# Recurrent stage: the bias of each norm carried as a constant per output channel

**Trace summary.** One profiled execution on the slowest core, in us unless ns is written; L12 is line 12 of the kernel. 1 busy time (PEld: TensorE's weight loads), 2 busy tenths in 40 slices (PEclk: granted clock), 3 DMA queues, 4 the chain that ended last, 5 costly groups with the idle time before them and its releaser, 6 DMA issues. The chain is left out here.

```text
span 592.7 us, 8058 instructions; the slowest of 8 cores (574.1 to 592.7 us)
## 1 busy us (share of the span) xinstructions
PE 526.3 (89%) x2630; PEld 345.9 (58%) x2630; DVE 406.9 (69%) x789; ACT 335.2 (57%) x630; POOL 177.4 (30%) x215
## 2 busy tenths in 40 slices
PE   7978999999877798879778999969999999998987
PEld 5734633333322145558456788748766866766975
DVE  2766597656862517968798877667877877877725
ACT  3302153445647858635456455567779778877453
POOL 5001102142351428542665566571211301000000
PEclk9867697559989969979999999999999999999999
DMA  4243061000200136039754320030001003000000
GB/s 116 90 136 82 24 152 52 9 11 3 69 15 2 62 112 226 1 89 232 267 173 133 123 91 1 1 116 19 0 6 54 1 4 91 0 1 0 2 2 9
DMA packets 27925, 38.15 MB, mean 64 GB/s; under 512 B 6466, under 2 KB 17840, under 8 KB 27440
## 3 DMA queue, kind: packets, MB, share of 16 engines
q1 hardware_dynamic: 27148, 36.59, 21.4%
q10 hardware_dynamic: 736, 1.05, 0.6%
HBM read 33.85 MB, written 2.49 MB: 61 GB/s over the span
## 5 line engine op out<-in xcount | busy, mean ns | idle before, releaser
L917 ACT ACTIVATE pt<-psum 128x1024 f32<-128x1024 f32 (+3 forms) x96 | 76.3, 811 | 104.7 <-PE psum L779 103.9
L1024 DVE TENSOR_REDUCE part_max<-psum 128x1 f32<-128x512 f32 (+3 forms) x152 | 91.8, 658 | 35.7 <-PE psum L762 27.6
L759 PE MATMUL psum<-ka,qa 72*128 72x512 bf16 (+3 forms) x192 | 68.3, 411 | 5.7 <-DMA ka<-rows_k 4.4
L708 POOL TENSOR_SCALAR_AFFINE_SELECT pt<-pt 128x256 f32<-128x256 f32 x64 | 25.9, 408 | 131.8 <-ACT pt L917 131.3
L976 ACT ACTIVATE va_g<-psum 128x512 f32<-128x512 f32 x66 | 39.5, 598 | 38.1 <-PE psum L856 35.8
L854 PE MATMUL psum<-h_hi,moe_hi 128*128 128x512 f32 x132 | 54.4, 412 | 2.9 <-ACT va_g L976 2.9
L779 PE MATMUL psum<-qa,ka 75*128 75x512 bf16 (+3 forms) x192 | 54.3, 377 | 2.9 <-DMA qa<-neg_t 1.9
L796 PE MATMUL psum<-pt,va_g 128*32 128x512 f32 (+3 forms) x384 | 50.9, 612 | 3.0 <-POOL pt L708 3.0
L127 PE MATMUL psum<-ident,centre 128*128 128x128 f32 x362 | 49.7, 297 | 4.0 <-DVE identb L292 4.0
L855 PE MATMUL psum<-h_hi,moe_lo 128*128 128x512 f32 x132 | 52.9, 401 | 0.0
L856 PE MATMUL psum<-h_lo,moe_hi 128*128 128x512 f32 x132 | 52.1, 395 | 0.0
(11 more groups left out here) (308 smaller groups left out, 1116.5 us busy)
## 6 DMA issues: line engine op xcount, KB each, us to landing
qa<-comb_rows SPq DMA_DIRECT2D x32, 256.0 KB, 4.9
ka<-comb_rows SPq DMA_DIRECT2D x32, 256.0 KB, 4.7
moe_raw<-in_moe_w SPq DMA_DIRECT2D x33, 192.0 KB, 3.6
wt_c<-in_channel_w SPq DMA_DIRECT2D x4, 512.0 KB, 3.7
qa<-rows_q SPq DMA_DIRECT2D x9, 192.0 KB
ka<-rows_k SPq DMA_DIRECT2D x9, 192.0 KB
part_od<-acc SPq DMA_DIRECT2D x16, 64.0 KB, 2.1
wmod<-in_L_wmod ACTq DMA_DIRECT2D x2, 384.0 KB, 7.8
```

Source lines behind the costliest of these rows:

```text
L759: mm = pe.matmul(bank[:, nk * h:nk * (h + 1)], qa[0:ROWS, g, h0 + h, chunk(i, P)], ka[0:ROWS, g, h0 + h, k0:k0 + nk], start=True, stop=Tru ...
L917: act.activation(pt[:, u % 4, :, 0:n], score_bank[u % 2][:, :, 0:n], ACT.Exp, scale=SCALE)\
L1024: dve.tensor_reduce(part_max[:, h0:h0 + heads, slot], bank_of("fill", f)[:, 0:heads * nk].rearrange("p (h n) -> p h n", h=heads), AX_X, AL ...
```

**Timings so far.**

| what | value |
|---|---|
| time, median of 3 executions | 590.94 us (590.08 to 621.96) |
| profiled execution: its own time | 594.44 us |
| profiled execution: span of the slowest core | 592.7 us (cores: 574.1 to 592.7) |
| PE busy | 526.3 us, 89% of the span |
| DVE busy | 406.9 us, 69% |
| ACT busy | 335.2 us, 57% |
| POOL busy | 177.4 us, 30% |
| granted PE clock of the slowest core | 0.922 over the span, 1.00 from 430 us on |
| stretch 430 to 530 us (100 us of full bodies) | PE 93.5, DVE 77.5, ACT 79.5, POOL 12.7 us busy |

**Computes.**

```python
for l in range(L):                                   # L = 4, C = 128 channels, T = 1024 tokens here
    h = layernorm(x, ln1_w[l], ln1_b[l])             # (x - mean) * rstd * w + b
    hh = time_shift(h)
    xk = h * tmk[l] + hh * (1 - tmk[l])              # xv and xr in the same way
    k, v = xk @ Wk[l].T, xv @ Wv[l].T
    sr = sigmoid(xr @ Wr[l].T)
    x = x + (sr * wkv(time_decay[l], time_first[l], k, v)) @ Wo[l].T
    h = layernorm(x, ln2_w[l], ln2_b[l])
    hh = time_shift(h)
    xk = h * cmk[l] + hh * (1 - cmk[l])
    xr = h * cmr[l] + hh * (1 - cmr[l])
    kf = square(relu(xk @ Wck[l].T))                 # 512 hidden channels
    x = x + sigmoid(xr @ Wcr[l].T) * (kf @ Wcv[l].T)
```

**Modification.** The bias is no longer added to the normalised rows. Column 0 of `hp_time` and `hp_channel`, the token in front of the sequence, holds minus the bias in place of zero. The bias reaches values, receptance, the 512 hidden channels and the gate as a constant per output channel: ten products with one column (`shifts`) write 7 columns of PSUM bank 7, ACT copies them to `consts` once per layer, and the activations that read those products take them as their bias. The keys carry no constant. Changed in the last unit too: `h_mid` gets no bias, `nought` holds minus the bias. The waits are renumbered.

```diff
+        consts = m.sb("consts", [P, 2, 7])
...
+                    if l:
+                        pool.wait_ge(r_psum, 4 * l - 3)
+                    pool.tensor_scalar(hp_time[:, 0:1], vec(LN1B, 2 * l), -1.0, None, ALU.mult).then_inc(a_kept, 1)
...
+                    if l:
+                        pool.wait_ge(cr_psum, 4 * l - 3)
+                        pool.wait_ge(mixed_k, 4 * l - 3)
+                    pool.tensor_scalar(hp_channel[:, 0:1], vec(LN2B, 2 * l), -1.0, None, ALU.mult).then_inc(cr_kept, 1)
...
                 def keys(u, q):
-                    pe.wait_ge(h_time, 2 * u + q + 1)
+                    pe.wait_ge(G.ln.scaled, ln_time(u, q) + 1)
...
+                def shifts(l):
+
+                    pe.wait_ge(a_kept, 7 * (l + 1))
+                    pe.wait_ge(c_in, 16 * (l + 1))
+                    pe.wait_ge(cr_kept, 3 * (l + 1))
+                    if l >= 2:
+                        pe.wait_ge(const_kept, l - 1)
+                    at, time, channel = CQ + 8 * (l % 2), vec(LN1B, 2 * l), vec(LN2B, 2 * l)
+                    into = [banks[:, 7, at + k:at + k + 1] for k in range(7)]
+                    for k, first in enumerate((V_HERE, R_HERE)):
+                        pe.matmul(into[k], wt_a[l % 2][:, first, :], time, start=True, stop=False, skip_group_check=True)
+                        pe.matmul(into[k], wt_a[l % 2][:, first + 1, :], time, start=False, stop=True, skip_group_check=True)
+                    for j in range(4):
+                        pe.matmul(into[2 + j], wt_c[l % 2][:, WCK + j, :], channel, start=True, stop=True, skip_group_check=True)
+                    pe.matmul(into[6], wt_c[l % 2][:, WCR_HERE, :], channel, start=True, stop=False, skip_group_check=True)
+                    pe.matmul(into[6], wt_c[l % 2][:, WCR_BEFORE, :], channel, start=False, stop=True, skip_group_check=True)\
+                        .then_inc(const_psum, 1)
+
                 def values(u, q):
                     wt = wt_a[u // 2 % 2]
+                    if q:
+                        pe.wait_ge(const_kept, u // 2 + 1)
...
                         down(p, 1, 3)
+                    if u % 2 and u + 1 < UNITS:
+                        shifts((u + 1) // 2)
...
                 keys(0, 1)
+                shifts(0)
                 in_centre(2)
...
-                    act.copy(v_s[:, chunk(q, CQ)], bank[6 + q]).then_inc(v_kept, 1)
+                    act.activation(v_s[:, chunk(q, CQ)], bank[6 + q], ACT.Identity, bias=shift(u, 0)).then_inc(v_kept, 1)
+
+                def shift(u, k):
+                    return consts[:, u // 2 % 2, k:k + 1]
+
+                def keep_shifts(l):
+                    act.wait_ge(const_psum, l + 1)
+                    act.copy(consts[:, l % 2, :], banks[:, 7, CQ + 8 * (l % 2):CQ + 8 * (l % 2) + 7]).then_inc(const_kept, 1)
+                    act.wait_ge(const_kept, l + 1)
...
-                    act.activation(rl[:, j, :], bank[6 + j % 2], ACT.Relu).then_inc(relu_done, 1)
+                    act.activation(rl[:, j, :], bank[6 + j % 2], ACT.Relu, bias=shift(u, 2 + j)).then_inc(relu_done, 1)
...
-                    act.activation(gates[:, 0:2, :], banks[:, at:at + 2, 0:CQ], ACT.Sigmoid).then_inc(time_sig, 1)
+                    act.activation(gates[:, 0:2, :], banks[:, at:at + 2, 0:CQ], ACT.Sigmoid, bias=shift(u, 1)).then_inc(time_sig, 1)
...
                     rstd(ln_time(u, 1), 1)
+                    if u % 2 == 0:
+                        keep_shifts(u // 2)
...
                 square(ln_in(3), 1)
+                keep_shifts(0)
                 keep_v(0, 0)
...
-                def time_bias(u, q):
-                    if u < UNITS:
-                        dve.wait_ge(G.ln.scaled, ln_time(u, q) + 1)
-                        dve.tensor_scalar(here(hp_time, u, q), here(hp_time, u, q), vec(LN1B, u), None, ALU.add).then_inc(h_time, 1)
-
...
-                def channel_bias(u, q):
-                    dve.wait_ge(G.ln.scaled, ln_channel(u, q) + 1)
-                    dve.tensor_scalar(here(hp_channel, u, q), here(hp_channel, u, q), vec(LN2B, u), None, ALU.add)\
-                        .then_inc(c_step, 1)
...
-                    link(dve.tensor_scalar(h_mid[:, :], h_mid[:, :], vec(LN2B, OWN_UNIT), None, ALU.add))
-
                     link(dve.copy_predicated(h_mid[:, 0:1], G.own[:, 0:1], nought[:, :]))
```

More of the change, by code:

```diff
@@ L1258, in stage_rwkv @@
         start = mem.sem("rw_start")
-        h_time = mem.sem("rw_h_time")
+        const_psum, const_kept = mem.sem("rw_const_psum"), mem.sem("rw_const_kept")
         c_step = mem.sem("rw_c_step")
@@ L1370, in _ @@
                 for l in range(1, LAYERS):
-                    sp.wait_ge(a_kept, 6 * l)
+                    sp.wait_ge(a_kept, 7 * l)
                     load_time_weights(l)
-                    sp.wait_ge(cr_kept, 2 * l)
+                    sp.wait_ge(cr_kept, 3 * l)
                     load_gate_weights(l)
@@ L1412, in gate_weights @@
                         .then_inc(cr_kept, 1)
-                for tile in (r_own, rw_own, x_own, nought):
+                    if l:
+                        pool.wait_ge(cr_psum, 4 * l - 3)
+                        pool.wait_ge(mixed_k, 4 * l - 3)
+                    pool.tensor_scalar(hp_channel[:, 0:1], vec(LN2B, 2 * l), -1.0, None, ALU.mult).then_inc(cr_kept, 1)
+                for tile in (r_own, rw_own, x_own):
                     pool.memset(tile[:, :], 0.0).then_inc(own_nought, 1)
+                pool.tensor_scalar(nought[:, :], vec(LN2B, OWN_UNIT), -1.0, None, ALU.mult).then_inc(own_nought, 1)
                 pool.wait_ge(start, 1)
@@ L1452, in keys @@
                 def keys(u, q):
-                    pe.wait_ge(h_time, 2 * u + q + 1)
+                    pe.wait_ge(G.ln.scaled, ln_time(u, q) + 1)
                     if q == 0:
-                        pe.wait_ge(a_kept, 6 * (u // 2 + 1))
+                        pe.wait_ge(a_kept, 7 * (u // 2 + 1))
                     wt = wt_a[u // 2 % 2]
@@ L1505, in gate @@
                     if u < OWN_UNIT:
-                        pe.wait_ge(c_step, 4 * u + 2 * q + 1)
+                        pe.wait_ge(G.ln.scaled, ln_channel(u, q) + 1)
                         now, last = here(hp_channel, u, q), before(hp_channel, u, q)
@@ L1511, in gate @@
                     if q == 0:
-                        pe.wait_ge(cr_kept, 2 * (u // 2 + 1))
+                        pe.wait_ge(cr_kept, 3 * (u // 2 + 1))
                     pe.wait_ge(G.ln.rstd, ln_channel(u, q) + 1)
@@ L1701, in inverse @@
                     if u == 0:
-                        act.wait_ge(start, 9)
+                        act.wait_ge(start, 7)
                     act.wait_ge(wkv_act, after_act(u, f"log_{q}"))
@@ L1721, in time_sigmoid @@
                     at = 0 if u else 4
-                    act.activation(gates[:, 0:2, :], banks[:, at:at + 2, 0:CQ], ACT.Sigmoid).then_inc(time_sig, 1)
+                    act.activation(gates[:, 0:2, :], banks[:, at:at + 2, 0:CQ], ACT.Sigmoid, bias=shift(u, 1)).then_inc(time_sig, 1)
                 def channel_sigmoid(u, n):
                     act.wait_ge(cr_psum, min(2 * u + 2, 2 * OWN_UNIT + 1))
-                    act.activation(gates[:, 2:2 + n, :], banks[:, 2:2 + n, 0:CQ], ACT.Sigmoid).then_inc(sig_done, 1)
+                    act.activation(gates[:, 2:2 + n, :], banks[:, 2:2 + n, 0:CQ], ACT.Sigmoid, bias=shift(u, 6))\
+                        .then_inc(sig_done, 1)
                 def last_experts():
@@ L1859, in time_scale, with channel_diff @@
                         ln_scale(dve, G, ln_time(u, q), here(hp_time, u, q), vec(LN1W, u), q, CQ)
-                def time_bias(u, q):
-                    if u < UNITS:
-                        dve.wait_ge(G.ln.scaled, ln_time(u, q) + 1)
-                        dve.tensor_scalar(here(hp_time, u, q), here(hp_time, u, q), vec(LN1B, u), None, ALU.add).then_inc(h_time, 1)
                 def channel_scale(u, q):
                     ln_scale(dve, G, ln_channel(u, q), here(hp_channel, u, q), vec(LN2W, u), q, CQ)
-                def channel_bias(u, q):
+                def channel_diff(u, q):
                     dve.wait_ge(G.ln.scaled, ln_channel(u, q) + 1)
-                    dve.tensor_scalar(here(hp_channel, u, q), here(hp_channel, u, q), vec(LN2B, u), None, ALU.add)\
-                        .then_inc(c_step, 1)
-                def channel_diff(u, q):
-                    dve.wait_ge(c_step, 4 * u + 2 * q + 1)
+                    if q == 0 and u % 2 == 0:
+                        dve.wait_ge(cr_kept, 3 * (u // 2 + 1))
                     if u:
@@ L1881, in channel_mix @@
                 def channel_mix(u, q):
-                    dve.wait_ge(c_step, 4 * u + 2 * q + 2)
+                    dve.wait_ge(c_step, 2 * u + q + 1)
                     dve.scalar_tensor_tensor(mix_c[:, q, :], diff_c[:, q, :], vec(CMK, u), before(hp_channel, u, q),
@@ L2078, in body @@
                     time_scale(u, 0)
-                    time_bias(u, 0)
```

(10 more changed lines are left out.)

**Forecast.** The prediction took the recurrent stage as bound by a chain alternating between PE and ACT. Its terms, 5.0 + 0.6 + 2.6 - 0.8 = 7.4 us slower, gave 598.3 us, with a range of 594.0 to 601.5 us.

**Effect.** Change in run time: +3.0%.

The changed kernel took 609.32 us (median of 4 executions, 604.8 to 613.73) against 590.51 us for the kernel before, a ratio of 1.0304 with a 95% interval of 1.0264 to 1.0343. A second set of executions on another occasion gave 604.81 us against 590.67 us, ratio 1.0232 (1.0158 to 1.0306). The ratios leave out executions in which the cores of one die ran at a lower clock, so they differ a little from the quotients of the medians. The change costs 14 to 19 us. The forecast was 598.3 us.

The account below looks back on a forecast made before the run.

Parts of the forecast that it names:

- The additions on DVE are hidden in the full bodies; removing them brings 0.8 us elsewhere: Six full bodies gain about nothing; last time mixing and the middle norm's mix gain 0.4 us each, 0.8 us in all.
- Three calls in front of the centring product cost 1.7 us each, and the copy 0.2: PE calls before the next unit's centring product add 5.0 us; copies in ACT's list before a square add 0.6 us.
- The price of a pass, 0.11 us: Pitch of narrow-product weight loads on PE; 20 loads make a call of shifts take about 2.2 us.
- The call at the stage's start costs 2.6 us: At the recurrent stage's start, shifts(0) stands ahead of the values and delays them, 2.6 us.
- the wait for POOL's gate weights: At the stage's start, shifts(0) must also await POOL's gate weights, ended at 401.73 us; part of the 2.6 us.
- Biases inside the activations are taken as free: Activations on ACT that read the constants as bias were claimed to cost nothing, 0 us.
- The clock stays where it is: Not stated in the prediction; its sum has no term for a change of PE's clock.
- The sum: Whole kernel: 5.0 + 0.6 + 2.6 - 0.8 = 7.4 us added, so 598.3 us, slower by 1.3%.

**Why the prediction was wrong.**

The measured cause of the slowdown is that the change takes 1 to 2 us off the kernel and puts 15 us or more on it, in three parts. The largest is the ten one-column products, which sit in PE's list in front of work that the chain waits for: 1.71 us for each of three in-body calls, copy of the constants included, and 2.2 us at the stage's start, 7.3 us in all. The second is PE's clock, which falls behind the narrow products and around the stage's start: 4.6 and 4.1 us on the slowest cores of the two profiled executions, 1.3 to 7.0 us on the others. The third is the bias operands, which lengthen twelve ACT instructions in every full body: with them alone added to the kernel before, it took 4.1 us more by the medians, and 3.8 us more from the first keys to the last instruction on cores with the full clock. The changed kernel took 609.3 us on one occasion and 604.8 on another; the kernel before took 590.5 and 590.7.

Point by point:

- *The additions on DVE are hidden in the full bodies; removing them brings 0.8 us elsewhere.* Right. With the additions gone and nothing put in their place, full bodies stayed at 21.47 us, and the last time mixing and the middle norm each became 0.4 us shorter. The sum left out the addition in front of the very first keys, another 0.5 us. The medians, 589.01 us against 590.99, give 2.0 us, with an interval of 0.1 to 3.2.
- *Three calls in front of the centring product cost 1.7 us each, and the copy 0.2.* Right, slightly high: 1.71 us together. The price of a pass, 0.11 us, came from a narrow product elsewhere in the trace and held to the digit. (Three times 1.7 is 5.1 and not 5.0.) A call of 128-column passes held PE for 2.23 us in place of 2.15, so up to 128 columns the width adds next to nothing.
- *The call at the stage's start costs 2.6 us.* Right at the full clock, slightly high: 9.89 us from the first keys to the first Sigmoid with the call and no bias operands, 7.69 with the removal alone, so 2.2 us. But the wait for POOL's gate weights in it did not exist: the row read for it belonged to the next layer.
- *Biases inside the activations are taken as free.* Wrong, and it is the step that should have been read from the trace. With a bias operand a Relu went from 384 to 472 ns and a Sigmoid of 512 columns from 597 to 687. In the changed kernel ACT is on the chain from the copies of v to the second Sigmoid, and a body grew by 0.55 us, about what six of its twelve operands cost at 0.09 us each. The kernel before already held the price: its Ln with a bias operand took 475 ns on 256 columns, its Exp without one 414, its Square of a PSUM bank without one 375. The Trainium skill, page "ScalarE: Activation LUTs", section "What ACT_TABLE_LOAD costs", says that each such pointer operand adds about 93 ns. The trace agrees with it: 88 and 90 ns here for Relu and Sigmoid.
- *The clock stays where it is.* Never said, and assumed. Before, no core's clock fell between its first Sigmoid of the stage and its last products. After, it fell to half (1.2 GHz in place of 2.4) behind 29 of 48 in-body calls in two profiled executions, for 1.3 us a time and 2.6 us in two of them. With the bias operands left out it fell behind 7 of 24, two of these for 2.6 us. With 128 columns in each product in place of one, the same number of passes and bodies of the same length, it fell behind none of 48. At the stage's start it fell behind the call on 4 of 16 cores with narrow products and on none of 16 with wide ones. So it is what the passes move and not how long PE is taken that brings the clock down behind a call. Why it falls behind some narrow calls and not behind others stays open. The Trainium skill, page "TensorE: Matmul & The Clock Gate", section "What's actually happening", says that PE's clock is set by how busy PE has been recently. The rows agree on the two levels; they also show the clock falling behind calls through which the profile calls PE busy.
- *The sum.* From the first keys to the last instruction a core with the full clock took 203.8 us in place of 193.4. With the 0.5 us gained ahead of the first keys, the change costs 9.9 us with a full clock, which would be 600.6 us. The forecast of 598.3 us comes near this in part by luck: it left out 3.8 us of bias operands, and its other terms were 1.3 us too high together. The falls of the clock make up what lies above. The time is that of the slowest core, and which core that is depends on the falls and also on when it reaches the stage: in one profiled execution the core that lost most to falls, 7.0 us, had reached the first keys at 376.5 us and ended at 587.3, while one that reached them at 395.6 and lost 4.6 us ended last, at 603.9. Added up for the second occasion, 590.7 + 9.9 + 4.1 gives 604.7 us, where 604.8 was measured. Of the 609.3 us of the first some 4 us are left without a cause: two of its four executions lay near 613 us and have no trace.

Where the forecast failed is therefore the term "taken as free", which measured 3.8 to 4.1 us, and a missing term for the clock, 4 to 5 us on the slowest core. The step that it was mostly made of, a call in front of the centring product, was the largest single part and was sized well. One kind of half-clock stretch is not explained, the one around the first keys that no added product can have brought. Before the change it stood on three of eight cores, beginning within 1 us behind the first keys, for 1.6 us each. After it, beginning 2.4 to 3.6 us ahead of the first keys, it stood on five of 16 cores with narrow products and on seven of 16 with wide ones. With the removal alone it stood on none of eight.

**What to carry to other kernels.**

An addition that its engine does while another engine is the one waited for is worth nothing when removed; look at what the next reader waits for before moving the work. The price of moving it is paid on the new engine: here a bias operand cost about 0.09 us per activation, on 256 and on 512 columns, and a product with one column cost PE almost as much as one with 128. Small products in the middle of a dense stretch can also bring the clock down behind them; giving them wide operands left the bodies as long and kept the clock up behind every call here.

**What the hardware showed that was not expected.**

- A one-column product of f32 takes nearly the same 0.11 us a pass as one with 128 columns: a call of 20 passes held PE for 2.15 and 2.23 us, and with either the body took 23.73 us, the clock being full.
- After about 2.2 us of one-column passes in a body PE's granted clock fell to half in 29 of 48 cases (7 of 24 in the kernel whose activations read no bias); after the same number of 128-column passes in 0 of 48.
- ACT pays 88 to 90 ns for a bias that comes from memory, for a Relu of 256 and a Sigmoid of 512 columns. The copy of v, which also changed from a copy to an activation, took 100 ns more.
- The falls come at different calls on different cores, one or two of three calls on each in the two profiled executions of the changed kernel. A core that ends late often has a low clock over its span: in the changed kernel one with a mean of 0.902 ended at 612.0 us, one with 0.959 in another execution at 583.9.
